# Turning the input rows of two loops with VectorE block transposes and on-chip transfers in place of TensorE transposes

## What was changed

From group 2 on in the first loop, and from group 1 on in the MLP, the rows are loaded in another order over partitions (`load_by_block`), so that partition 32a + i, slot t, holds row 128a + 32t + i of the group. They are normalised as before. VectorE then transposes every 32x32 block (`flip_blocks`, four instructions of 128x384), and sixteen transfers from on-chip memory to on-chip memory (`move`, 48 KB each, pieces of 512 bytes) bring the blocks to their partitions. TensorE's transposes of these groups and their waits go. ScalarE's copies read the moved rows from on-chip memory and not from PSUM; in the first loop the copy `xt_f` is the target of the transfers, so that one of ScalarE's two copies a chunk goes. In the MLP the statistics move from m = 5 to 3 and the scaling from m = 7 to 4, with the flip behind it. The MLP still loads h in the old order for the residual, so h is read twice; x as well. In the diff, what uses the semaphores of `q` belongs to the first loop, what uses those of `mlp` to the MLP. The flipped blocks of the first loop lie in `hid`, so `hid_rows` waits for the transfers.

```diff
+    by_block = lambda a: a.rearrange("(g a t i) d -> g i a t d", a=T, t=T, i=P // T)
+    h_blocks, x_blocks = by_block(h_d), by_block(x.rearrange("b n d -> (b n) d"))
...
+        WVQO = sb("wvqo", [P, 3, C, D])
+        WV, WQ, WO = (WVQO[:, i, :, :] for i in range(3))
...
+        SQ = 32
+        EB = D // SQ
+        MOVES, BY_TILE = 16 * T * T, 16 * T
+        x_flipped = flat(hid).rearrange("p (e n) -> p e n", e=EB)
...
         def normalise(dve, g):
-            dve.wait_ge(mlp["h_loaded"], g * 16 + 16)
+            if isinstance(g, int) and g == 0:
+                dve.wait_ge(mlp["h_loaded"], 16)
+            else:
+                dve.wait_ge(mlp["hp_loaded"], g * BY_TILE)
...
+        def flip_blocks(dve, g):
+
+            dve.wait_ge(mlp["n2_ready"], g + 1)
+            if not (isinstance(g, int) and g == 1):
+                dve.wait_ge(mlp["n2x_moved"], (g - 1) * MOVES)
+            for t in range(T):
+                ins = nc.vector.transpose(flipped[:, :, t * SQ:(t + 1) * SQ], n2[:, t, :].rearrange("p (e i) -> p e i", e=EB))
+            ins.then_inc(mlp["n2x"], 1)
...
         def turned_high(act, g, odd, c):
-            act.wait_ge(mlp["n2t_mm"], g * C + c + 1)
-            nc.scalar.activation(affine(g)[:, c, :], bank[TB[c]][:, :], ACT.Identity, bias=b2c[:, c:c + 1],
+            if isinstance(g, int) and g == 0:
+                act.wait_ge(mlp["n2t_mm"], c + 1)
+                rows_t = bank[TB[c]][:, :]
+            else:
+                act.wait_ge(mlp["n2x_moved"], g * MOVES)
+                rows_t = turned_rows[:, c, :]
+            nc.scalar.activation(affine(g)[:, c, :], rows_t, ACT.Identity, bias=b2c[:, c:c + 1],
...
+            def load_by_block(g):
+
+                if isinstance(g, int) and g == 1:
+                    sp.wait_ge(mlp["n2t_mm"], C)
+                else:
+                    sp.wait_ge(mlp["n2_ready"], g)
+                    sp.wait_ge(mlp["n2x"], g - 1)
+                for a in range(T):
+                    sp.dma_start(n2[a * SQ:(a + 1) * SQ, :, :], h_blocks[g][:, a, :, :]).then_inc(mlp["hp_loaded"], 16)
+
+            def move(g):
+
+                sp.wait_ge(mlp["n2t_taken"], g * C)
+                sp.wait_ge(mlp["n2x"], g)
+                for a in range(T):
+                    for r in range(T):
+                        sp.dma_start(turned_rows[r * SQ:(r + 1) * SQ, :, a * P:(a + 1) * P],
+                                     flipped[a * SQ:(a + 1) * SQ, r::T, :]).then_inc(mlp["n2x_moved"], 16)
+
             def group(g, odd, first, last, second=False):
+                if not last:
+                    load_by_block(g + 1)
                 if not first:
                     store(g - 1)
                 if not last:
                     load(g + 1)
+                    move(g + 1)
...
-                    if m == 5 and not last:
+                    if m == 3 and not last:
                         normalise(dve, g + 1)
-                    if m == 7 and not last:
+                    if m == 4 and not last:
                         scale_rows(dve, g + 1)
+                        flip_blocks(dve, g + 1)
...
-                    if not last and TURN_AT <= m < TURN_AT + C:
-                        turn(pe, g + 1, m - TURN_AT)
...
+                    def move(g):
+
+                        sp.wait_ge(q["x_flip"], g - 1)
+                        sp.wait_ge(q["att_mm"], g)
+                        for a in range(T):
+                            for r in range(T):
+                                sp.dma_start(xt_f[r * SQ:(r + 1) * SQ, :, a * P:(a + 1) * P],
+                                             x_flipped[a * SQ:(a + 1) * SQ, r::T, :]).then_inc(q["x_moved"], 16)
+
                         if far is not None:
+                            load_by_block(far)
                             load(far)
                         if b is not None:
                             sp.wait_ge(h_ready, b * T + T)
                             sp.dma_start(h_g[b], y_sb[:, :, 0:D]).then_inc(h_stored, 16)
+                        if far is not None:
+                            move(far)
...
+                    def xt_high(g):
+
+                        act.wait_ge(q["x_moved"], (g - 1) * MOVES)
+                        for c in range(C):
+                            nc.scalar.copy(XT[0][:, c, 0:GT], xt_f[:, c, :]).then_inc(q["xt_hi"], 1)
+                        act.wait_ge(q["xt_hi"], g * 3 + C)
+                        nc.scalar.copy(XT[0][:, :, GT:GT + L], XT[0][:, :, 0:L]).then_inc(q["xt_wrap"], 1)
+
+                        if b is not None:
+                            k_take(b, (1,))
                         if nxt is not None:
-                            xt_take(nxt)
+                            xt_high(nxt)
                         if b is not None:
-                            k_take(b, (1, 2))
+                            k_take(b, (2,))
...
+                    def flip_blocks_x(g):
+
+                        dve.wait_ge(q["xn_ready"], g * T + T)
+                        for t in range(T):
+                            ins = nc.vector.transpose(x_flipped[:, :, t * SQ:(t + 1) * SQ], xn[:, t, :].rearrange("p (e i) -> p e i", e=EB))
+                        ins.then_inc(q["x_flip"], 1)
...
                     def hid_rows(g):
+                        dve.wait_ge(q["x_moved"], (min(g + 1, G - 2) if isinstance(g, int) else g + 1) * MOVES)
...
                         if b is not None:
                             merge(b)
+                        if far is not None:
+                            flip_blocks_x(far)
...
                             fn_t(a)
-                        if nxt is not None:
-                            xt(nxt)
                         if b is not None:
                             keys(b, (1,))
```

More of the change, by code:

```diff
@@ L106, in program @@
         WK = [sb(f"wk{i}", [P, C, D], F32R) for i in range(2)]
-        WV = sb("wv", [P, C, D])
-        WQ = sb("wq", [P, C, D])
-        WO = sb("wo", [P, C, D])
+        WVQO = sb("wvqo", [P, 3, C, D])
+        WV, WQ, WO = (WVQO[:, i, :, :] for i in range(3))
         names = ("gb1", "gb2", "gb3", "g1", "b1", "bq", "bk", "bv", "wr", "cT", "bqT", "bkT", "bvT")
@@ L216, in program @@
         y_f = q_blk[:, :, :].rearrange("p b s -> p (b s)")[:, 0:C * GT].rearrange("p (c n) -> p c n", c=C)
+        flipped = U[:, :, :, :, :].rearrange("p c h b k -> p (c h b k)")[:, 0:T * D].rearrange("p (e n) -> p e n", e=EB)
+        turned_rows = WVQO[:, :, :, :].rearrange("p w c n -> p (w c n)")[:, 0:C * GT].rearrange("p (c n) -> p c n", c=C)
         mlp_stats, mlp_mv, mlp_var, mlp_rstd = stats, mv, small[:, X_VAR, :], small[:, X_RSTD, :]
@@ L221, in program @@
         mlp = {n: sem("mlp_" + n) for n in ("h_loaded x1_loaded stat_step var_ready rstd_ready n2_ready res_step res_ready n2t_mm n2t_taken n2t_hi "
-                                   "n2t_lo h_mm gelu_done h_hi h_lo out_mm out_tile out_taken stored "
+                                   "hp_loaded n2x n2x_moved n2t_lo h_mm gelu_done h_hi h_lo out_mm out_tile out_taken stored "
                                    "small_loaded w1_loaded0 w1_loaded1 w1_loaded2 w1_hi w1_lo "
@@ L231, in rows_in, with stat_rows @@
             return res if isinstance(g, int) and g == 0 else h_in
+        def stat_rows(g):
+            return res if isinstance(g, int) and g == 0 else n2
         def normalise(dve, g):
-            dve.wait_ge(mlp["h_loaded"], g * 16 + 16)
+            if isinstance(g, int) and g == 0:
+                dve.wait_ge(mlp["h_loaded"], 16)
+            else:
+                dve.wait_ge(mlp["hp_loaded"], g * BY_TILE)
             for t in range(T):
-                ins = nc.vector.bn_stats(mlp_stats[:, t, :], rows_in(g)[:, t, :])
+                ins = nc.vector.bn_stats(mlp_stats[:, t, :], stat_rows(g)[:, t, :])
             ins.then_inc(mlp["stat_step"], 1)
@@ L247, in scale_rows @@
         def scale_rows(dve, g):
-            dve.wait_ge(mlp["n2t_mm"], g * C)
             dve.wait_ge(mlp["rstd_ready"], g + 1)
             for t in range(T):
-                ins = nc.vector.tensor_scalar(n2[:, t, :], rows_in(g)[:, t, :], mlp_mv[:, t, 0:1], mlp_rstd[:, t:t + 1],
+                ins = nc.vector.tensor_scalar(n2[:, t, :], stat_rows(g)[:, t, :], mlp_mv[:, t, 0:1], mlp_rstd[:, t:t + 1],
                                               ALU.subtract, ALU.mult)
             ins.then_inc(mlp["n2_ready"], 1)
+        def flip_blocks(dve, g):
[5 more added lines that the diff above has]
+            ins.then_inc(mlp["n2x"], 1)
         def power(pool, g):
@@ L304, in turn @@
             if c == 2:
-                pe.wait_ge(mlp["n2t_taken"], g * C + 1)
+                pe.wait_ge(mlp["n2t_taken"], 1)
             for t in range(T):
@@ L486, in program @@
             q = {n: sem(n, c1) for n in (
-                "x_loaded adj_loaded x1_stored "
+                "x_loaded xp_loaded adj_loaded x1_stored x_flip x_moved "
```

(39 more changed lines are left out.)

## What the kernel has to compute

```
g   = layernorm(x)                                        # (128, 64, 384)
q, k = g @ W1.T + b1, g @ W2.T + b2
att = einsum('bnd,bmd->bnm', q, k) / 28.0                 # three masked softmaxes of it
g1  = fusion_att @ g @ W3.T + b3
g2  = no_self_att @ g1 @ W4.T + b4
x1  = x + g1 + g2
n   = layernorm(layernorm(x1)) * ln1_g + ln1_b            # routed attention and mixing of n
h   = layernorm(x1) + where(routed, attention(n), mixing(n))
n2  = layernorm(h) * ln2_g + ln2_b
y   = h + gelu(n2 @ Wf1 + bf1) @ Wf2 + bf2                # 384 -> 1536 -> 384
out = x1 + y                                              # with the residuals as in the code
```

## The kernel as it stood

| | before |
|---|---|
| median of 3 runs | 1734.65 us |
| the profiled execution's own time | 1734.45 us |
| its span in the profile | 1732.2 us |
| TensorE matmul (PE) busy | 1716.3 us, 99% |
| VectorE (DVE) busy | 1128.8 us, 65% |
| ScalarE (ACT) busy | 641.7 us, 37% |
| granted TensorE clock | 0.999 |
| DMA, hardware queue of SyncE | 64880 packets, 87.63 MB, 15.0% of 16 engines' span |
| chain that ended last | PE 98%, DVE 2% |

### Its profile

The page is one execution under the profiler, slowest core; times in us unless marked ns, Lnnn a source line. Parts: engine busy times, 40 slices in busy tenths (PEclk is TensorE's granted clock), DMA queues, the critical chain, the costliest instruction groups (busy, mean ns, idle before and its releaser), DMA issues.

```text
span 1732.2 us, 38236 instructions
## 1 busy us (share of the span) xinstructions
PE 1716.3 (99%) x15355; PEld 1498.5 (87%) x15355; DVE 1128.8 (65%) x2746; ACT 641.7 (37%) x1255; POOL 91.1 (5%) x68
## 2 busy tenths in 40 slices
PE   9999999999999999999999999999999999999999
PEld 7888888888888888888768999999999999999998
DVE  5888888888888888888775444544544444554443
ACT  3554555444544545454452222222212222222221
POOL 3000000000001000000000000000000000000000
PEclk9999999999999999999999999999999999999999
DMA  6111111111111101110411111011111101111100
GB/s 177 40 41 38 40 58 58 39 54 36 43 58 39 58 36 39 58 55 22 147 56 55 55 56 55 22 45 42 54 54 54 42 30 36 54 54 54 55 19 19
DMA packets 66844, 88.92 MB, mean 51 GB/s; under 512 B 12066, under 2 KB 66340, under 8 KB 66788
## 3 DMA queue, kind: packets, MB, share of 16 engines
q1 hardware_dynamic: 64880, 87.63, 15.0%
q0 software_dynamic: 560, 0.29, 0.1%
q10 hardware_dynamic: 1348, 0.21, 0.1%
HBM read 50.37 MB, written 37.75 MB: 51 GB/s over the span
## 4 chain that ended last, share of the span: by engine, by line
PE 98%; DVE 2%; ACT 0%; issue 0%; DVEq 0%; ACTq 0%
PE bank L1418 30%; PE bank L319 23%; PE bank L465 23%; PE bank L1614 3%; PE bank L1513 2%; PE bank L1642 2%; PE bank L1587 2%; PE bank L1470 1%; PE bank L1625 1%; PE bank L1445 1%; PE bank L307 1%; PE bank L1526 1%; PE bank L1575 1%; PE bank L1650 1%; PE bank L1556 1%; PE bank L1564 1%
## 5 line engine op out<-in xcount | busy, mean ns | idle before, releaser
L465 PE MATMUL bank<-w2s,hid 128*128 128x384 f32 x2304 | 437.1, 338 | 1.2 <-DVE hid L334 1.2
L465 PEld LDWEIGHTS bank<-w2s,hid 128*128 128x128 f32 x2304 | 404.4, 188 | 14.9 <-DVE hid L334 2.0
L395 ACT ACTIVATE kT<-bank,hb 128x512 f32<-128x512 f32 x192 | 132.3, 689 | 629.1 <-PE bank L319 622.6
L332 DVE CAST hid<-kT 128x512 fp32r<-128x512 f32 x192 | 82.1, 427 | 412.7 <-ACT kT L395 411.9
L319 PE MATMUL bank<-nht,w1s 128*128 128x512 f32 x864 | 216.8, 395 | 0.6 <-DVE nht L298 0.6
L319 PEld LDWEIGHTS bank<-nht,w1s 128*128 128x128 f32 x864 | 160.4, 188 | 31.5 <-DVE nht L298 1.0
L319 PE MATMUL bank<-wk,w1s 128*128 128x512 f32 x576 | 149.5, 394 | 0.0
L334 DVE TENSOR_TENSOR hid<-kT,hid 128x512 fp32r<-128x512 f32 x192 | 133.0, 693 | 6.6
L319 PEld LDWEIGHTS bank<-wk,w1s 128*128 128x128 f32 x576 | 106.6, 187 | 17.5
L1418 PE MATMUL bank<-w3t,xt 128*128 128x384 f32 x576 | 119.2, 352 | 0.0
L1418 PEld LDWEIGHTS bank<-w3t,xt 128*128 128x128 f32 x576 | 99.2, 188 | 13.1 <-issue 7.6
(11 more groups left out here) (289 smaller groups left out, 2318.4 us busy)
## 6 DMA issues: line engine op xcount, KB each, us to landing
x_in<-in_x SPq DMA_DIRECT2D x16, 768.0 KB, 4.6
x_scratch<-x SPq DMA_DIRECT2D x16, 768.0 KB, 3.6
x<-x_scratch SPq DMA_DIRECT2D x16, 768.0 KB, 6.1
h_scratch<-y_sb SPq DMA_DIRECT2D x15, 768.0 KB, 3.6
hid<-h_scratch SPq DMA_DIRECT2D x15, 768.0 KB, 4.5
out<-y_sb SPq DMA_DIRECT2D x15, 768.0 KB, 3.6
w_raw<-in_L_ffn_W SPq DMA_DIRECT2D x3, 768.0 KB, 7.7
w_raw<-in_L_ffn_W SPq DMA_DIRECT2D x4, 576.0 KB, 10.6
```

Source lines behind the costliest of these rows:

```text
L332: nc.vector.tensor_copy(HID[0][:, m % R3, :], hid_f[:, m % R3, :]).then_inc(mlp["h_hi"], 1)
L395: nc.scalar.activation(hid_f[:, m % R3, :], bank[4 + m % 2][:, :], ACT.Gelu, bias=hb[:, m:m + 1]).then_inc(mlp["gelu_done"], 1)
L465: mm = nc.tensor.matmul(bank[t][:, 0:D], HID[a][:, k % R3, ts], W2S[b][:, k, :], start=(k == 0 and i == 0), stop=(k == FC - 1 and i == 2))
```

## Timing with the edit

Faster: a run takes 1.4% less time than it did.

The changed kernel takes 1710.24 us (median; 1709.82 to 1711.18), the kernel before 1734.72 us measured beside it (1732.81 to 1735.16). The ratio is 0.9862, with a 95% interval of 0.9845 to 0.9879: faster by 1.4%, 24.5 us. That lies in the forecast range (1692 to 1716), but the forecast gain was 36 us.

A forecast was written before the change was run, and what follows sets the result against it. The prediction took TensorE to bound both loops. Removed transposes were to save 17.5 us in the first loop and 18.5 in the MLP, together 36, less nothing to 5 for VectorE: likeliest 1699 us, range 1692 to 1716.

The forecast's parts named there:

- 0 to 5 us for VectorE: First loop: VectorE's load rising from 83% to about 88% may delay feeding TensorE; nothing to 5 us in all.
- What TensorE sheds comes off the time: Both loops: work leaving TensorE's queue shortens the time unless a new wait opens; 18.5 us in the MLP, 36 together.
- The same sum for the first loop: First loop: twelve transposes of 1.25 us leave TensorE in each of 14 groups, 17.5 us gained.
- The price of a block transpose: VectorE, each group: four block transposes of 128x384 at 0.41 us each, like a scaling pass; 1.7 us added.
- fitted in VectorE's idle time: MLP: scaling and flipping need 3.3 us against 3.02 us of rest; 2.2 us of slack absorb that.
- two estimates: Sixteen transfers of a group take 8 to 10 us; in the MLP ScalarE wants the rows 8 us after the flip.
- The strongest way to a slower kernel: MLP: serial transfers land 20 us after the flip, ScalarE's GELU waits 7 us in 15 groups; about 1800 us; slower 0.09.

## Looking back

### Why the prediction was right, and where it was wrong

The forecast was 1699 us, in a range of 1692 to 1716; the kernel took 1710.24 us where it had taken 1734.72. The direction and the mechanism in the MLP were right, and two thirds of the gain came. Part of the hit is the width of the range. The forecast's own terms, 36 us gained less 0 to 5 us for VectorE, reach from 1699 to 1704 us; none of them gives 1710, and the sum has no term for the 12 us above 1704 that the range also allowed.

**What TensorE sheds comes off the time: right in the MLP.** There, 18.5 us were forecast, 0.41 us for the four transposes in each of three hidden chunks of 15 groups. The part from the MLP's first down product on became 17.9 us shorter (818.59 to 800.69 us), and with the MLP changed alone the kernel took 1717.35 us, 17.2 less than before.

**The same sum for the first loop missed; this is the step that failed.** There, 17.5 us were forecast, 1.25 us for the twelve transposes of each of 14 groups, less nothing to 5 us in all for VectorE's higher load. The loop gave 7.0. Per iteration 1.34 us left TensorE's queue, and 0.77 came back, so that the iteration went from 53.02 to 52.44 us. That is some 11 us over 14 iterations, and only 0.20 of the 0.77 comes from work added to VectorE. The other 0.57 is a wait that the forecast had no term for. A further 0.7 us went at the one step on entering the repeated part, where a kernel with only the MLP changed lost 0.6 as well; its cause stays open.

**The main cause of the missing time is a wait that the transposes had hidden.** Between the broadcast of the scores and the gather of the picked rows, VectorE ranks the scores for 6.2 us. TensorE had 7.13 us of other work there, 1.34 of it now gone, and 5.79 are fewer than 6.2: it is idle 0.51 us before each gather, and the gather comes 0.57 us later than its work alone would bring it. With the three passes for equal scores left out of the ranking, the changed kernel took 1704.05 us and that wait was gone; the same cut in the kernel before changed nothing (1734.08 us, ratio 0.9997). The forecast looked at the share of VectorE's busy time, 83% in that loop, which says nothing of this wait: the timeline before showed the ranking ending at 422.61 us and the gather starting at 423.51, 0.9 us of room, of which the step from the ranking's end to the gather needs 0.15, against 1.34 us to be taken. Of the 0.57 us, 0.38 came back. The other 0.19 turned into a shorter wait behind it, for ScalarE's copy of the gathered rows. In the changed kernel ScalarE was idle 0.39 us before that copy; with the shorter ranking it comes to it straight from its copy before. No run here changes ScalarE's order.

**The smaller part is the flip's place.** VectorE's four block transposes stood between the merge and the low parts of the next operand, where it had rested 1.44 us, and took 1.95, which made the next product 0.20 us longer. With the scaling put into a wait of 1.8 us that VectorE has anyway, and the flip ahead of the merge in the scaling's old place, that was gone and the kernel took 1706.40 us; the wait before the gather stayed. With this order and the shorter ranking together it took 1700.91 us. That is near the forecast, but this kernel also leaves out the rule for equal scores.

**The price of a block transpose was a little low.** It was put at the 0.41 us of a scaling pass (1.65 us for four); four took 1.95 us. The profile's mean of one is 547 ns in the MLP, against 474 for the scaling. The Trainium skill, Vector Engine (DVE) Microarchitecture Reference, section 3.8, The reshape front-end and per-opcode configuration, calls the transpose pipelined to sustain one element per cycle per lane. The trace agrees in the main, as a transpose takes 547 ns and a scaling pass of as many elements 474. In the MLP all this fitted in VectorE's idle time, as was forecast.

**The transfers: two estimates erred and the errors met.** It was said that the transfers of a group would take 8 to 10 us and that 8 us were there before ScalarE wants the rows. They took about 11.7 us, because the queue issues them one by one at 0.64 us each (10.26 us for sixteen) and the last lands 2.0 us after its issue began. The time there was is 11.7 us as well (1123.81 to 1135.54). The forecast put the end of the flip near 1141.8 and ScalarE's use near 1150. In the trace before, that is where a flip behind the split of chunk m = 6 would end, and where ScalarE's second copy starts (1149.99). The change puts the flip at m = 4, behind a split that ended at 1130.07, and ScalarE's first copy started at 1145.38; with 3.3 us for scaling and flip that would have left 12.0 us. So the transfers land just in time; ScalarE waited for them in four groups between 960 and 1650 us, 2.5 us in all, and TensorE did not wait. The Trainium skill, DMA: Bandwidth & Descriptors, section Rules for kernel authors, says to coalesce small transfers, as those under 64 KB mostly pay overhead. The trace agrees: 48 KB on chip land in 2.0 us, and 768 KB in one piece from device memory in 4.5.

**The strongest way to a slower kernel did not come.** It assumed over 1 us for each transfer, 20 us from the flip to the last landing and about 1800 us; the trace has 0.64 and 11.7.

### What to carry to other kernels

In this kernel, work taken from the saturated engine came off the time only up to the slack of the other engines' chains that it had covered. So, in a kernel like it: for each place where it is taken out, find the next wait in that engine's program, and compare the chain behind it (here a 6.2 us ranking) with the work that is left in front (5.79 us). A busy share tells nothing of it; the slack at that one wait does. Work that is added to an engine which runs its queue in order belongs into a wait that it already has. Here a copy cut into sixteen small transfers cost sixteen times the issue, and had to be started that much earlier.

### What the runs showed of the hardware

- Sixteen on-chip transfers of 48 KB (32 partitions, pieces of 512 bytes) from one queue take 0.64 us each to issue, where a transfer of 768 KB takes 0.40 to 0.45. They carry the same 768 KB together, and their number sets the 11.7 us to the last landing: a load of 768 KB in one transfer lands in 4.5 us.
- TensorE's chained float32 transposes of 128x128 cost 0.10 us each in a full queue (twelve in 1.25 us), while the profile shows 274 ns for one. VectorE's block transposes of the same four tiles of 128x384 take 1.95 us: the exchange pays here because VectorE had time to spare.
- Packets of the hardware queue doubled (64880 to 133552) and its share of the DMA engines went from 15.0% to 28.2%, and the MLP's products became no slower: the mean of its down products is 338 ns before and 336 after.
